# Graph layer kernel: a node loop one stage deeper, its bias as a row of the gathered chunks, and one-hots laid out node by node

### What is the reference?

```python
h = maximum(layernorm(x), 0)
x = x + segment_sum(h[src] * edge_weight[:, None], dst) @ W_neigh + b_neigh + h @ W_self.T

seg_sum = segment_sum(edge_attr, src); seg_max = segment_max(edge_attr, src)   # 0 where a node has no edge
seg_mean = seg_sum / maximum(count, 1)
x = x + relu(concatenate([seg_sum, seg_max, seg_mean, u], 1) @ W1 + b1) @ W2 + b2
```

### What was edited?

All of it is in the node loop.

- VectorE normalises two rounds ahead instead of one, and TensorE multiplies `edges` of a round after `hidden` of the next one. `turn` of the next round stands before `outer`, `selves` after it. hT gets its own PSUM room in two of the banks of z, as the eight banks are now one tensor, and relu and hT are one activation each.
- The bias (three bf16 parts) is a 97th row of each gathered chunk, and row 97 of `pick` is ones, so `neighbours` adds it. GpSimd's addition goes, `finish` reads x itself, and the load of x waits for `finish` of four rounds before. GpSimd issues its loads without a limit of its own.
- The one-hots are stored as (node, block), the block innermost, and compare 16-bit operands only; TensorE reads its weights with a step of 8 elements.
- Two of the four operations that split v go to ScalarE, each handed over by a semaphore.

```diff
-        ps = [ctx.enter_context(nc.psum_tensor(f"ps{n}", [P, 512], F32)) for n in range(8)]
+        ps_all = ctx.enter_context(nc.psum_tensor("ps", [P, 8 * 512], F32))
+        ps = [ps_all[:, 512 * n:512 * n + 512] for n in range(8)]
...
-        one_hot = [part_of(arena, SL, GT, P).rearrange("p k c -> p (k c)").bitcast(BF16)
-                   .rearrange("p (n k c) -> p n k c", n=2, c=P) for _ in range(2)]
-        sel = [one_hot[b][:, 0, :, :] for b in range(2)]
+        one_hot = [part_of(arena, P, GT, P).rearrange("p k c -> p (k c)").bitcast(BF16)
+                   .rearrange("p (n c k) -> p n c k", n=2, c=P) for _ in range(2)]
+        sel = [one_hot[b][0:SL, 0, :, :] for b in range(2)]
         pick = [one_hot[b][:, 1, :, :] for b in range(2)]
-        near = [part_of(arena, SL, GT) for _ in range(2)]
+        near = [part_of(arena, SL, GT // 2).bitcast(BF16) for _ in range(2)]
+        bias_left = part_of(arena, P, D)
+        bias_part = part_of(arena, P, KEY).bitcast(BF16).rearrange("p (n c) -> p n c", n=PARTS)
...
+        iota_x = xg_all[:, 0:GT * P // 2].bitcast(BF16).rearrange("p (c k) -> p c k", k=GT)
+        end_b = xg_all[0:SL, GT * P // 2:(GT * P + NWP) // 2].bitcast(BF16)
...
-        o_bank, hT_bank, pp_bank, z_bank, v_bank = (0, 1), 2, 3, (4, 5, 6, 7), 2
-
-        w = {n: sem(f"win_{n}") for n in ("x_short", "biased", "perm", "pp", "u", "z", "hid", "v_ps", "v", "sel", "pick",
-                                          "picked", "h", "hT_ps", "hT", "o_ps", "y")}
+        o_bank, pp_bank, z_bank, v_bank = (0, 1), 3, (4, 5, 6, 7), 2
+        z_all = ps_all[:, 4 * 512:8 * 512].rearrange("p (q c) -> p q c", c=512)
+        z_ps = z_all[:, :, 0:2 * SL]
+        hT_ps = z_all[:, 0:2, 2 * SL:2 * SL + 2 * P]
...
-                        sp.wait_ge(w["biased"], g - RING + 1)
+                        sp.wait_ge(w["y"], g - RING + 1)
...
-                for g in range(AHEAD):
+                for g in range(WG):
                     load(g)
-                for g in range(WG):
-                    b = g % RING
-                    if g + AHEAD < WG:
-                        load(g + AHEAD)
-                    pool.wait_ge(x_loaded[b], nth(g) * 16)
-                    if g >= RING:
-                        pool.wait_ge(stored[b], (nth(g) - 1) * 16)
-                    nc.gpsimd.tensor_tensor(y[b][:, :, :], x_in[b][:, :, :], biasb[:, :].unsqueeze(1).to_broadcast([P, GT, D]),
-                                            ALU.add).then_inc(w["biased"], 1)
...
                 def select(g):
                     if g >= 2:
                         dve.wait_ge(w["o_ps"], g - 1)
-                    nc.vector.tensor_tensor(sel[g % 2][:, :, :], iota_n[0:SL, :].unsqueeze(1).to_broadcast([SL, GT, P]),
-                                            end_n[:, g * GT:g * GT + GT].unsqueeze(2).to_broadcast([SL, GT, P]),
+                    nc.vector.tensor_tensor(sel[g % 2][:, :, :], iota_x[0:SL, :, :],
+                                            end_b[:, g * GT:g * GT + GT].unsqueeze(1).to_broadcast([SL, P, GT]),
                                             ALU.is_equal).then_inc(w["sel"], 1)
 
                 def picks(g):
@@ -1017,8 +1017,8 @@
                         dve.wait_ge(w["picked"], g - 1)
                     own(nc.vector.tensor_tensor(near[c][:, :], chunk[b][0:CH, :, KEY], first_of[0:CH, g * GT:g * GT + GT],
                                                 ALU.subtract))
-                    nc.vector.tensor_tensor(pick[c][:, :, :], iota_n[0:CH, :].unsqueeze(1).to_broadcast([CH, GT, P]),
-                                            near[c][:, :].unsqueeze(2).to_broadcast([CH, GT, P]),
+                    nc.vector.tensor_tensor(pick[c][0:CH, :, :], iota_x[0:CH, :, :],
+                                            near[c][:, :].unsqueeze(1).to_broadcast([CH, P, GT]),
                                             ALU.is_equal).then_inc(w["pick"], 1)
 
                 def centre(g):
@@ -1028,38 +1028,66 @@
                 def finish(g):
                     b = g % RING
                     dve.wait_ge(w["o_ps"], g + 1)
-                    dve.wait_ge(w["biased"], g + 1)
-                    nc.vector.tensor_tensor(y[b][:, :, :], y[b][:, :, :],
+                    if g >= RING:
+                        dve.wait_ge(stored[b], (nth(g) - 1) * 16)
+                    nc.vector.tensor_tensor(y[b][:, :, :], x_in[b][:, :, :],
                                             ps[o_bank[g % 2]][:, :].rearrange("p (k c) -> p k c", c=D),
                                             ALU.add).then_inc(w["y"], 1)
 
-                def values(g):
+                def value(g):
                     dve.wait_ge(w["v_ps"], g + 1)
                     if g >= 1:
-                        dve.wait_ge(w["o_ps"], g)
-                    own(nc.vector.tensor_tensor(v_sb[:, :, :], ps[v_bank][0:SL, :].rearrange("p (k c) -> p k c", c=D),
-                                                c0b[0:SL, :].unsqueeze(1).to_broadcast([SL, GT, D]), ALU.subtract))
-                    split(own, v_part, v_sb[:, :, :], v_left[:, :, :]).then_inc(w["v"], 1)
-
+                        dve.wait_ge(w["high"], g)
+                    nc.vector.tensor_tensor(v_sb[:, :, :], ps[v_bank][0:SL, :].rearrange("p (k c) -> p k c", c=D),
+                                            c0b[0:SL, :].unsqueeze(1).to_broadcast([SL, GT, D]),
+                                            ALU.subtract).then_inc(w["v0"], 1)
+
+                def value_left(g):
+                    dve.wait_ge(w["high"], g + 1)
+                    nc.vector.tensor_tensor(v_left[:, :, :], v_sb[:, :, :], v_part[:, :, 0, :],
+                                            ALU.subtract).then_inc(w["left"], 1)
+
+                def value_low(g):
+                    dve.wait_ge(w["mid"], g + 1)
+                    nc.vector.tensor_tensor(v_part[:, :, 2, :], v_left[:, :, :], v_part[:, :, 1, :],
+                                            ALU.subtract).then_inc(w["v"], 1)
+
+                def bias_row():
+                    own(nc.vector.tensor_copy(bias_part[:, 0, :], biasb[:, :]))
+                    own(nc.vector.tensor_tensor(bias_left[:, :], biasb[:, :], bias_part[:, 0, :], ALU.subtract))
+                    own(nc.vector.tensor_copy(bias_part[:, 1, :], bias_left[:, :]))
+                    own(nc.vector.tensor_tensor(bias_part[:, 2, :], bias_left[:, :], bias_part[:, 1, :], ALU.subtract))
+                    for c in range(2):
+                        own(nc.vector.memset(pick[c][CH:KC, :, :], 1.0))
+                    for b in range(RING):
+                        own(nc.vector.tensor_copy(chunk_p[b][CH:KC, :, :, :],
+                                                  bias_part[CH:KC, :, :].unsqueeze(1).to_broadcast([1, GT, PARTS, D])))
+                    dve.sem_inc(w["bias"], 1)
+
+                own(nc.vector.tensor_copy(iota_x, iota_n[:, :].unsqueeze(2).to_broadcast([P, P, GT])))
+                own(nc.vector.tensor_copy(end_b, end_n[:, :]))
                 permute(0)
-                centre(0)
-                norm_sum(dve, 0, cn0 + 1)
+                for g in range(2):
+                    centre(g)
+                    norm_sum(dve, g, cn0 + g + 1)
                 norm_scale(dve, own, 0, cn0 + 1, None).then_inc(w["h"], 1)
+                bias_row()
                 for g in range(WG):
                     scans(g)
                     if g + 1 < WG:
                         permute(g + 1)
-                    select(g)
+                        norm_scale(dve, own, (g + 1) % 2, cn0 + g + 2, None).then_inc(w["h"], 1)
                     picks(g)
-                    if g + 1 < WG:
-                        centre(g + 1)
+                    if g + 2 < WG:
+                        centre(g + 2)
                     if g >= 1:
                         finish(g - 1)
-                    if g + 1 < WG:
-                        norm_sum(dve, (g + 1) % 2, cn0 + g + 2)
-                    values(g)
-                    if g + 1 < WG:
-                        norm_scale(dve, own, (g + 1) % 2, cn0 + g + 2, None).then_inc(w["h"], 1)
+                    select(g)
+                    value(g)
+                    if g + 2 < WG:
+                        norm_sum(dve, g % 2, cn0 + g + 3)
+                    value_left(g)
+                    value_low(g)
                 finish(WG - 1)
 
             @block.tensor
...
 
                 def hidden(g):
                     pe.wait_ge(w["u"], g + 1)
-                    if g >= 1:
-                        pe.wait_ge(w["hid"], g)
+                    pe.wait_ge(w["hT"], g + 1)
                     for j, part in enumerate((sums, tops, means)):
                         for q in range(4):
                             last = nc.tensor.matmul(
@@ -1094,7 +1121,7 @@
                 def outer(g):
                     pe.wait_ge(w["hid"], g + 1)
                     if g >= 1:
-                        pe.wait_ge(w["v"], g)
```

(71 more changed lines are left out.)

### Where does the old version spend its time?

How to read it: one execution, slowest core, us unless ns; L and a number is a source line. 1 busy time by engine, 2 the same in 40 slices (tenths; PEclk the granted TensorE clock), 3 DMA queues, 4 the chain that set the end, 5 groups by cost and what they waited for, 6 DMA issues and landing times. The chain is left out here.

```text
span 2462.2 us, 42264 instructions
## 1 busy us (share of the span) xinstructions
PE 1384.7 (56%) x14884; PEld 1143.7 (46%) x14885; DVE 1830.0 (74%) x3754; ACT 419.5 (17%) x986; POOL 1229.9 (50%) x1502
## 2 busy tenths in 40 slices
PE   4656664200014443327777777777777777777775
PEld 3444443100013332216666666666666666666664
DVE  5676767300688886648888888888888888888886
ACT  1121211000001111102221212121212121212121
POOL 7777777777747777744232323232333233333320
PEclk9555555555555555556666666666666666666765
DMA  9500001100632222236444444444444444444430
GB/s 254 74 13 13 12 13 38 40 13 13 149 77 78 78 78 64 64 80 125 97 106 97 105 98 104 99 103 98 105 99 103 99 104 99 104 98 103 100 88 21
DMA packets 405259, 203.65 MB, mean 83 GB/s; under 512 B 370375, under 2 KB 377799, under 8 KB 404407
## 3 DMA queue, kind: packets, MB, share of 16 engines
q1 hardware_dynamic: 254792, 93.02, 17.8%
q0 software_dynamic: 46976, 72.79, 12.8%
q10 hardware_dynamic: 103312, 35.54, 5.8%
HBM read 138.46 MB, written 62.73 MB: 82 GB/s over the span
## 5 line engine op out<-in xcount | busy, mean ns | idle before, releaser
L962 POOL DMA_DIRECT2D rows<-by_win x98 | 54.1, 552 | 864.6 <-DVE arena L1002 835.4
L591 POOL DMA_INDIRECT xg_all<-in_x_dram,idx_src x391 | 386.5, 989 | 149.5 <-issue 118.5
L597 POOL DMA_INDIRECT by_win<-rows,idx_win x391 | 390.9, 1000 | 127.4 <-issue 127.4
L426 PE MATMUL ps<-ident,h 128*128 128x128 f32 x588 | 151.9, 408 | 178.4 <-DVE h L411 178.4
L1099 PE MATMUL ps<-w_sb,arena 128*96 128x64 f32 x1568 | 199.0, 295 | 75.7 <-ACT arena L1168 75.7
L1133 PE MATMUL ps<-wsT,hT 128*128 128x128 f32 x784 | 203.3, 441 | 67.3 <-ACT hT L441 67.3
L1118 PE MATMUL ps<-arena 96*128 96x64 bf16 x2352 | 109.2, 213 | 226.3 <-DVE arena L435 226.3
L1099 PEld LDWEIGHTS ps<-w_sb,arena 128*96 128x96 f32 x1568 | 183.8, 206 | 104.8 <-ACT arena L1168 104.8
L441 ACT ACTIVATE hT<-ps 128x512 f32<-128x512 f32 x147 | 87.8, 597 | 807.6 <-PE ps L426 807.6
L1087 PE MATMUL ps<-arena,w1r 32*128 32x192 f32 x2352 | 225.4, 549 | 0.0
L1133 PEld LDWEIGHTS ps<-wsT,hT 128*128 128x128 f32 x784 | 174.4, 327 | 104.2 <-ACT hT L441 104.2
(11 more groups left out here) (183 smaller groups left out, 2844.1 us busy)
## 6 DMA issues: line engine op xcount, KB each, us to landing
rows<-message SPq DMA_DIRECT2D x784, 36.4 KB, 1.7
rows<-flag_d POOLq DMA_DIRECT2D x392, 72.0 KB, 3.3
rows<-in_x_dram SPq DMA_DIRECT2D x97, 256.0 KB, 4.1
out_dram<-rows ACTq DMA_DIRECT2D x97, 256.0 KB, 2.6
message<-m_row SPq DMA_DIRECT2D x48, 388.0 KB, 2.3
zeros<-slot_d POOLq DMA_DIRECT2D x98, 144.0 KB, 3.5
by_win<-zeros ACTq DMA_DIRECT2D x12, 808.5 KB
arena<-by_win SPq DMA_DIRECT2D x7, 1386.0 KB, 9.4
```

Source lines behind the costliest of these rows:

```text
L426: last = nc.tensor.transpose(ps[bank][:, P * k:P * k + P], h[b][:, 2 * k:2 * k + 2, :].rearrange("p a c -> p (a c)"), ident[:, :])
L591: nc.gpsimd.indirect_dma_start(out=xg[g % RX][:, t % GT, :], out_offset=None, in_=x, in_offset=bass.IndirectOffsetOnAxis(ap=idx_src[:, t:t ...
L597: nc.gpsimd.indirect_dma_start(out=by_win, out_offset=bass.IndirectOffsetOnAxis(ap=idx_win[0:parts, t:t + 1], axis=0), in_=rows[0:parts, t ...
```

### How fast was the old version?

| | |
|---|---|
| time, median of 3 runs | 2462.32 us (2460.99 to 2463.71) |
| profiled execution: its time, its span | 2463.98 us, 2462.2 us |
| busy share of the span | PE 56%, DVE 74%, ACT 17%, POOL 50% |
| a stretch of the node loop, 1400 to 1600 us | PE 143.8, DVE 174.4, ACT 41.4, POOL 63.6 us busy of 200; granted clock 0.67 |
| DMA in that stretch | busy share 0.45, 100 GB/s |
| one round in the timeline, TensorE | hidden 2.30, permute 0.87, outer 1.57, neighbours 0.91, edges 0.86, turn 0.65, selves 2.07 us |
| the round that begins at 1851 us, granted clock 0.50 | outer 2.82, neighbours 1.49, edges 1.44, turn 1.10 us |
| VectorE, one operation | 512 fp32 elements (value, left, low, centred x, h, finish) 0.69 us, a cast of 512 to bf16 0.42 us, scans 0.55 and 0.53, means 0.34 us |
| ScalarE, one operation | hT 0.60, square 0.64, relu 0.42 us (four of them) |
| x load, from issue to landing | 4.1 us |

### Faster or slower?

Run time went down by 6.1%.

The changed kernel takes 2311.9 us (median of 8 runs, 2308.2 to 2314.0) against 2462.0 us before: a ratio of 0.939, 95% interval 0.938 to 0.940, or 150 us less. That is the forecast direction, but 97 us short of the 247 us forecast, and the time lies just above the stated range.

What follows compares the result with a forecast made beforehand. A dependency cycle through TensorE and VectorE was to bound the node loop: 6.3 plus 4.4 us, taken as 11.0 us; 2.57 us times 98 saves 252 us, less a few of setup, giving 2215 us, range 2140 to 2310.

Steps and rivals of the forecast that it cites:

- The sum's length of a round: Node loop: a round falls from 13.57 us to 11.0 us, saving 2.57 us in each of 98 rounds.
- allowance for the clock: Node loop: 10.7 us taken as 11.0 us, because some rounds have outer at 2.8 instead of 1.6 us.
- VectorE's own work: Node loop: VectorE's busy time a round, about 11.7 us, would fall to about 8.6 us.
- the three savings: VectorE, per round: 1.3 us from GpSimd's bias addition, 0.84 us from two casts, 1.06 us from two one-hots.
- The cycle: Node loop's dependencies: 6.3 us on TensorE from scans to v, 4.4 us on VectorE from v, together 10.7 us.
- What bounded the kernel before: Node loop: VectorE, busy about 11.7 of 13.57 us a round; GpSimd's addition holding up its scaling cost 1.3 us.
- The one-hots at double rate: Two one-hots on VectorE: 16-bit unit-step data cuts each from 1.22 to about 0.69 us, 1.06 us together.
- The strided loads: TensorE's one-hot weights: 0.1 us more for each of 48 loads gives rounds of about 14 us, kernel about 2500 us.
- The x loads: Node loop: they start later, after finish of four rounds before, but land in 4.1 us, well within a round.

### Why was the prediction wrong?

**The cause.** The change saved 150 us because it took turn, the evacuation of hT and selves out of the cycle of dependencies that set the round, and because VectorE's saved work counts once that cycle is shorter. In steps: the deeper order alone took the kernel from 2461.3 to 2376.0 us (85 us); the bias row and the split of v on top of it, to 2245.4 us (131 us more); the new one-hots then cost 66 us, to 2311.9 us. It saved 97 us less than forecast because in 62 of 97 rounds TensorE ran permute, turn and outer at 1.2 GHz. Filling TensorE's idle time before hidden with useless matmuls, and nothing else, raised the granted clock from about 0.69 to 1.00 and took the kernel from 2311.9 to 2102.2 us.

**The sum's length of a round** was the step that failed, in its allowance for the clock. The forecast added a cycle of 6.3 us on TensorE and 4.4 us on VectorE, together 10.7 us, and took 11.0 us because part of the rounds run outer at a lower clock. That allowance was 0.3 us; measured it is 1.1 us, the mean round of 12.08 less the 10.95 us of a round with permute, turn and outer at 2.4 GHz. It was too small in two ways. The low clock lengthened not only outer (2.71 against 1.49 us) but also turn (1.12 against 0.66) and permute (0.87 against 0.54), 2.0 us in a round where hidden was slow too; and this happened in 62 of 97 rounds, 42 of them with the whole 2.0 us. The trace before already had the granted clock of 0.67, and outer at 2.8 us in 36 of 97 rounds. At that count and 2.0 us each the allowance would have been 0.7 us (an estimate from these numbers), not 0.3. Why the changed kernel has 62 such rounds and not 36 is not shown.

In the whole sum: the forecast saved 2.57 us a round, 13.57 to 11.0; measured it is 1.62 us, 13.70 to 12.08. Over the loop that is 95 of the missing 97 us. The round after was 1.08 us longer than forecast (0.8 us in the clock, 0.25 us in the cycle) and the round before 0.13 us longer than the stretch from 1400 to 2350 us had shown. (VectorE's own work was put at 8.6 us, where 11.7 less the three savings is 8.5; nothing hangs on it.)

**The cycle** was right as a path, and partly by luck in its size. From hidden to v the trace has 6.27 us where the sum had 6.3, but edges took 1.65 us instead of 0.86, because its weights are now read with a step of eight, and permute 0.54 instead of 0.87; the two errors and the overlaps nearly cancel. The 2.30 us for hidden was already its price at 1.2 GHz: with the idle time filled it took 1.26 us. From v to hidden it is 4.7 us where the sum had 4.4.

**The idle time** did not go away with the shorter round; it moved, and the clock went on falling. Before, TensorE was idle for 2.5 us while VectorE split v. The clock stood at 2.4 GHz in that time and fell behind edges, so that selves and hidden, in this round turn too, ran at 1.2 GHz. These lines are from the timeline and the windows of the kernel before (stretch, length, TensorE's busy time and instructions, granted clock, DMA share, GB/s).

```profile
1803.15 0.86 PE L1118 MATMUL ps<-arena 96*128 96x64 bf16 x24 [2.49 <-DVE arena L435]
```

```profile
1802.00:1802.50 0.50, 0.00 (x0) 1.00 0.44 70
...
1804.00:1804.50 0.50, 0.50 (x4) 0.50 0.35 66
```

After, it is idle for 1.5 to 2.3 us while VectorE finishes the split and scans, and hidden and edges behind it run at 1.2 GHz in most rounds. The Trainium skill, "TensorE: Matmul & The Clock Gate", section "HAM oscillation — how this bites in real kernels", describes a loop whose waits throttle the clock again each time. The traces here agree, though its waits are for transfers and last 3 to 5 us, and the filled gap shows the price, 210 us.

**What bounded the kernel before** was misread, though it did no harm to the sum. The forecast counted 1.3 us a round that GpSimd's addition cost VectorE. That hold-up was real (the scaling took 1.48 us on average, 0.17 us where the addition did not run), but with the bias as a chunk row alone the kernel before took 2461.5 us, no change: VectorE waited instead for ScalarE's square of the centred nodes, which stood behind relu and hidden. The timeline before closes this cycle:

```profile
1799.96 0.69 DVE L1040 TENSOR_TENSOR arena<-ps,c0b 96x512 f32<-96x512 f32 x1 [0.42 <-PE ps L1099]
...
1803.15 0.69 DVE L411 SCALAR_TENSOR_TENSOR h<-xc,stat 128x512 f32<-128x512 f32 x1
...
1803.90 1.08 PE L426 MATMUL ps<-ident,h 128*128 128x128 f32 x4
...
1805.01 0.60 ACT L441 ACTIVATE hT<-ps 128x512 f32<-128x512 f32 x1 [5.14 <-PE ps L426]
...
1805.66 2.08 PE L1133 MATMUL ps<-wsT,hT 128*128 128x128 f32 x8 [0.69 <-ACT hT L441]
...
1807.67 2.30 PE L1087 MATMUL ps<-arena,w1r 32*128 32x192 f32 x24
...
1810.04 1.35 ACT L1168 ACTIVATE arena<-ps,hbias 128x192 f32<-128x192 f32 x4 [4.43 <-PE ps L1087]
...
1811.45 1.57 PE L1099 MATMUL ps<-w_sb,arena 128*96 128x64 f32 x16 [0.68 <-ACT arena L1168]
...
1813.06 0.69 DVE L1040 TENSOR_TENSOR arena<-ps,c0b 96x512 f32<-96x512 f32 x1 [0.42 <-PE ps L1099]
```

These are v, h, turn, hT, selves, hidden, relu, outer and the next v, each beginning within 0.1 us of the end of the one before it; only between v and h lies the rest of VectorE's split of v, done at 1803.01. The deeper order cuts the cycle between hT and hidden; with that order alone the kernel took 2376.0 us.

**The one-hots at double rate** were forecast right as durations, 0.69 us, and wrong in worth. With them put back alone the changed kernel took 2245.4 us, 66 us less. Their saving of 1.07 us on VectorE went mostly into its wait for v, and TensorE's weight loads with a step of eight cost 0.2 us in the low-clock edges and 0.7 us in neighbours at full clock. Most of the 66 us are slow rounds: with the old one-hots there are 32 of 12.8 us in place of 42 of 13.0 and 20 in between. With the gap filled the sign turns: 2102.2 us with the new one-hots, 2164.1 us with the old. Why the old ones give fewer slow rounds when the gap is open is not settled; in their trace TensorE is idle even longer before hidden, 3.0 us in fast rounds.

**The strided loads** were the forecast's strongest way to a slower kernel: 0.1 us more for each of 48 loads of one-hot weights, so that TensorE's work would pass VectorE's. Measured it is 0.03 us each at full clock (0.7 us for 24); the mechanism was real and a third of the size.

**The x loads**, which now wait for the finish of four rounds before, did no harm, as forecast: no wait of VectorE for them stands among the waits of the loop.

### What carries over to other kernels?

An engine that is busy for 87% of a loop need not set its pace: close the cycle of dependencies in the timeline, from one operation to the same one a round later, before counting a saving on that engine. Where TensorE's idle time recurs in every round, price each TensorE step in the cycle at both granted clocks and count how many rounds of the trace had which; the clock can be worth more than the change. And judge a part of a change with the clock it will run at: the same new one-hots cost 66 us with the idle time open and won 62 us with it filled.

### What did the runs show of the hardware?

- Sixteen matmuls of no use (1.91 us a round) in an idle time of 1.5 to 2.3 us kept the granted clock at 1.00 over the loop and made the kernel 9% faster, 2102.2 against 2311.9 us. Hidden fell from 2.26 to 1.26 us.
- 24 bf16 matmuls of 64 columns with weights read at a step of eight elements took 1.60 to 1.65 us at either clock. With unit step they took 0.91 us at 2.4 GHz and 1.46 us at 1.2 GHz.
- Groups of fp32 matmuls at 2.4 and at 1.2 GHz: 24 of 192 columns (hidden) 1.26 and 2.30 us, 16 of 64 columns (outer) 1.49 and 2.71 us, four transposes of 128 x 128 (turn) 0.66 and 1.12 us.
- A GpSimd addition from SBUF to SBUF of 1.28 us held up a VectorE scaling of 8 elements until its own end, so that this took 1.53 instead of 0.17 us, and stretched a 16-bit one-hot from 0.68 to 1.08 us.
